# One pass less for the residual base: h times (1 + root) plus shift on ScalarE

### What does this kernel compute?

```python
h = patches @ W.T + b + pos
n = (h - mean(h)) / sqrt(var(h) + 1e-5)          # layernorm without weights
x = (n - mean(n)) * rsqrt(var(n) + 1e-5) * ln_w + ln_b
h = h + n + (mamba2(x) * sigmoid(x @ gate_w + gate_b)) @ out_w + out_b
h = h + moe(layernorm(h))
```

### What does the change do?

ScalarE scales h by 1 + root where it scaled by root, so that h is in its result. GpSimd makes 1 + root from the four roots after its power (98x4 elements), and in the step `base` adds the output bias alone. The overwriting of h by the next group's embedding waits for ScalarE's activations and no longer for GpSimd. GpSimd's power waits for ScalarE's reading of the roots of the group before, a wait it had through `base` before.

```diff
+        root1 = sb("root1", [H, TILES])
+        root1_done = Count(sem("one_plus_root_done"), 1)
...
             def norm1(g):
                 pool.wait_ge(roots_asked.sem, roots_asked.at(g, 1))
+                if g:
+                    pool.wait_ge(normed.sem, normed.at(g, 0))
                 gp.tensor_tensor(roots[:, :], roots_in[:, :], power[0:H, :], ALU.pow).then_inc(roots_done.sem, 1)
+                pool.wait_ge(roots_done.sem, roots_done.at(g, 1))
+                gp.tensor_tensor(root1[:, :], roots[:, 0:TILES], ones[0:H, 0:TILES], ALU.add).then_inc(root1_done.sem, 1)
 
             def add_base(g):
                 pool.wait_ge(normed.sem, normed.at(g, 1))
-                flat = [t[:, :, :].rearrange("p j n -> p (j n)") for t in (base, h1)]
-                gp.tensor_tensor(flat[0], flat[0], flat[1], ALU.add).then_inc(pool_front.mark(), 1)
-                pool.wait_ge(pool_front.sem, pool_front.now())
                 gp.tensor_tensor(base[:, :, :], base[:, :, :], outb.unsqueeze(1).to_broadcast([H, TILES, MODEL]),
                                  ALU.add).then_inc(base_ready.sem, 1)
...
             def norm_residual(g):
                 act.wait_ge(shift_ready.sem, shift_ready.at(g, 1))
+                act.wait_ge(root1_done.sem, root1_done.at(g, 1))
...
                 for j in range(TILES):
-                    ins = A(base[:, j, :], h1[:, j, :], ACT.Identity, bias=small[:, 4, j:j + 1], scale=roots[:, j:j + 1])
+                    ins = A(base[:, j, :], h1[:, j, :], ACT.Identity, bias=small[:, 4, j:j + 1], scale=root1[:, j:j + 1])
...
             def embed(g, s):
                 if s == 0:
-                    if base_ready.any(g, 0):
-                        dve.wait_ge(base_ready.sem, base_ready.at(g, 0))
+                    if normed.any(g, 0):
+                        dve.wait_ge(normed.sem, normed.at(g, 0))
```

More of the change, by code:

```diff
@@ L387, in build @@
         act_front = Chain(sem("act_front_step"))
-        pool_front, pool_back = Chain(sem("pool_front_step")), Chain(sem("pool_back_step"))
+        pool_back = Chain(sem("pool_back_step"))
         def walk(steps):
```

### What did one profiled run look like?

How to read it: one execution, slowest core, us unless ns; L and a number is a source line. 1 busy time by engine, 2 the same in 40 slices (tenths; PEclk the granted TensorE clock), 3 DMA queues, 4 the chain that set the end, 5 groups by cost and what they waited for, 6 DMA issues and landing times. The chain is left out here.

```text
span 572.9 us, 12621 instructions; the slowest of 8 cores (568.9 to 574.0 us)
## 1 busy us (share of the span) xinstructions
PE 508.2 (89%) x4437; PEld 362.2 (63%) x4437; DVE 492.0 (86%) x1249; ACT 358.6 (63%) x909; POOL 314.9 (55%) x348
## 2 busy tenths in 40 slices
PE   1967587799899999999999999999999998999985
PEld 1945354755668566866667666856686666665654
DVE  3779989779799999999999999989999999977553
ACT  2157387458664975777585966587558758655421
POOL 8557355413863585538734874376634655483422
PEclk9959669869999999999999999999999999999989
DMA  8645020000001200030002100120000000000100
GB/s 233 228 137 132 11 86 0 23 1 2 2 1 36 93 1 2 6 122 2 2 1 69 60 1 2 43 87 1 2 25 20 3 2 21 23 3 0 37 8 24
DMA packets 9734, 22.20 MB, mean 39 GB/s; under 512 B 1382, under 2 KB 4582, under 8 KB 9672
## 3 DMA queue, kind: packets, MB, share of 16 engines
q1 hardware_dynamic: 9672, 21.41, 12.4%
HBM read 16.59 MB, written 2.41 MB: 33 GB/s over the span
## 5 line engine op out<-in xcount | busy, mean ns | idle before, releaser
L572 POOL TENSOR_TENSOR resth_lo<-fh,resth_hi 128x8 f16<-128x8 f32 x96 | 29.4, 307 | 118.1 <-ACT fh_hi L771 118.0
L574 POOL TENSOR_TENSOR fh_lo<-fh,fh_hi 128x384 f16<-128x384 f32 x96 | 89.0, 927 | 0.0
L1010 DVE SCALAR_TENSOR_TENSOR conv<-xpad,cols,conv 128x392 f32<-128x392 f32 x96 | 84.7, 884 | 2.3
L763 ACT ACTIVATE ft<-gate 128x392 f32<-128x392 f32 x96 | 47.3, 493 | 54.8 <-PE gate L1544 53.1
L1562 PE MATMUL down<-down_hi,fh_hi 128*128 128x192 f16 x288 | 71.6, 248 | 10.2 <-DVE acc L1237 9.5
L1214 DVE SCALAR_TENSOR_TENSOR ft<-ft,gate 128x392 f32<-128x392 f32 x96 | 53.5, 557 | 24.0 <-ACT ft L763 23.6
L1564 PE MATMUL down<-down_hi,fh_lo 128*128 128x192 f16 x288 | 71.1, 247 | 0.0
L1563 PE MATMUL down<-down_lo,fh_hi 128*128 128x192 f16 x288 | 71.1, 247 | 0.0
L1223 DVE TENSOR_TENSOR fh<-ft,up 128x392 f32<-128x392 f32 x96 | 52.6, 548 | 0.5
L1320 PE MATMUL mix<-tok_hi,pat_hi 128*98 128x192 f16 x192 | 37.9, 261 | 14.6 <-ACT pat_hi L600 11.9
L771 ACT ACTIVATE fh_hi<-fh 128x384 f16<-128x384 f32 x96 | 49.4, 515 | 0.0
(11 more groups left out here) (298 smaller groups left out, 1785.3 us busy)
## 6 DMA issues: line engine op xcount, KB each, us to landing
patches<-in_patches SPq DMA_DIRECT2D x16, 588.0 KB, 6.4
out<-acc SPq DMA_DIRECT2D x8, 288.0 KB, 2.2
ft<-in_experts_gate SPq DMA_DIRECT2D x2, 384.0 KB, 3.6
fh<-in_experts_up SPq DMA_DIRECT2D x2, 384.0 KB, 3.7
acc<-h SPq DMA_DIRECT2D x8, 73.5 KB
conv<-in_tok_w SPq DMA_DIRECT2D x1, 576.0 KB, 3.8
y<-in_out_weights SPq DMA_DIRECT2D x1, 576.0 KB, 13.1
zb<-in_w SPq DMA_DIRECT2D x1, 547.0 KB, 10.1
```

The lines of the kernel that those rows point to most:

```text
L574: gp.tensor_tensor(fh_lo[:, e % 2, k, :], fh[:, (t - 1) % 2, 0:MAIN], fh_hi[:, e % 2, k, :], ALU.subtract).then_inc(flo_ready.sem, 1)
L763: A(ft[:, t % 2, :], gate_ps[t % 2][:, 0:T], ACT.Tanh, scale=0.5).then_inc(ft_ready.sem, 1)
L1010: ins = V.scalar_tensor_tensor(out, xpad[:, k, :, tap:tap + TOKENS], col["conv_w"][:, TAPS * k + tap:TAPS * k + tap + 1], out, ALU.mult, A ...
```

### How long did it take before?

| what | value |
|---|---|
| time, median of 3 (lowest to highest) | 575.24 us (574.97 to 576.43) |
| the profiled execution's own time | 575.95 us |
| its span on the slowest core, core 0 (the page's header) | 574.0 us (572.9) |
| spans of the eight cores | 568.9 to 574.0 us |
| granted TensorE clock, die 0 / die 1 | 0.951 / 0.951 |
| busy: PE, DVE, ACT, POOL | 508.2, 492.0, 358.6, 314.9 us |
| HBM, mean over the span | 33 GB/s |

### What was predicted before the run?

VectorE and TensorE, both busy some 96% of the time, were taken to set the pace together. Of 5.5 us VectorE time saved, a little under half reaches the end: 575.2 - 2.4 = 572.8 us, range 569.8 to 575.6.

### Faster or slower?

Change in run time: -0.66%.

| | before | after |
|---|---|---|
| median of 4 runs (lowest to highest) | 575.26 us (574.97 to 576.43) | 571.62 us (571.14 to 572.38) |
| ratio, 95% interval | | 0.9934 (0.9920 to 0.9948) |
| the profiled execution's own time | 575.95 us | 571.32 us |
| busy: DVE, POOL, PE, mean of the eight cores | 491.6, 313.8, 507.6 us | 484.7, 299.1, 506.1 us |

A forecast was written before the change was run, and what follows sets the result against it.

The forecast's parts named there:

- The mechanism: At the turn's end, each wide GpSimd add holds one VectorE instruction with SBUF operands until about the add's own end.
- VectorE's time: VectorE's saving over the whole kernel: 4.7 us from bs plus some from the prologue, say 5.5 us.
- at least five of eight: 4.7 us, with some more from collisions of the prologue: The second collision, on bs at the turn's end, disappears: 0.94 us per group in at least five of eight groups.
- A little under half of it reaches the end: TensorE is as busy as VectorE, so part of the 5.5 us becomes VectorE idle time; the end gets 2.4 us.
- The eight adds of 1: Tiny GpSimd adds behind the powers, estimated at well under 0.5 us each; ScalarE's wait for them is met long before.
- The earlier release of h: Brings nothing: h's overwrite at 305.05 shows no idle time before it, 1.4 us after the second add's end.
- The way to the other side: VectorE, 0.9 us ahead, is held by GpSimd's low-part subtractions in each group; 577.5 us. Slower by over 0.3%: chance 0.10.

### Why the prediction held for the time, and where it missed the place

The change takes one of two wide GpSimd adds per group away. A hold is meant here as the time by which a VectorE instruction is longer while such an add runs. bs is a product at the end of a group's front, cs the one behind it, a tap one step of the convolution; a reading pass is a wide GpSimd instruction that reads SBUF.

- **The time.** Forecast 572.8 us (569.8 to 575.6) with 0.60 on faster by over 0.3%; measured 571.62 us, 0.66% faster.
- **The mechanism: right.** The claim was that each of the two adds holds one VectorE instruction with SBUF operands until about its own end, and that one add fewer is one hold fewer. With the new form and one idle reading pass put back, the kernel took 573.80 us (the kernel before, run beside it, 575.9), over half of the gain lost; with fills of about the same length in that place, which read nothing, it took 571.54 us, nothing lost. Softplus, norm, tap and bs instructions all show it; bs went from 1.49 to 0.56 us in five groups. The Trainium skill, SBUF — State Buffer, section "Who interferes with whom", states that a VectorE instruction with two SBUF inputs contends with a GpSimd instruction that reads SBUF and not with one that only writes it. The traces agree: three taps took 1.94 us beside the fills and 4.69 beside two reading passes.
- **VectorE's time: too small.** Forecast 5.5 us less work, measured 6.8 us less busy time (491.6 to 484.7, mean of the eight cores). Of it 3.7 us are bs in groups 3 to 6, 2.6 us lie before group 3 and 0.5 us in the last stretch, where bs gives 0.93 and other instructions take 0.4 more.
- **The place: wrong.** The step that failed is "at least five of eight: 4.7 us, with some more from collisions of the prologue": the sum was drawn from bs in the five later groups, and 0.8 us were left for the start, where VectorE saved 2.6. In four of these five groups the 0.93 us are lost in full. VectorE reaches the second half of the embedding's add 0.9 us sooner and waits there 0.9 us for TensorE's product, and from bs to that add it is 3.06 us before and after. Only the last group, which no embedding follows, keeps them. The larger part of the gain comes from groups 0 to 2: a softplus step (1.44 us), a norm step (0.44) and a tap (1.15, less 0.39 of a new wait). With the new form in groups 0 to 2 alone the kernel was 2.5 us faster than before, with it in groups 3 to 7 alone 1.2 us.
- **"A little under half of it reaches the end": near by luck.** That part of VectorE's saving would turn into idle time behind TensorE was right. The end got 3.6 of VectorE's 6.8 us. But the halving was meant as a discount on every group. In truth the early groups and the last one pass on nearly all of it and groups 3 to 6 nothing: two errors, the prologue set too small and the middle too large, cancelled.
- **Small terms.** The eight adds of 1 took 0.20 us each, under the 0.5 allowed. The earlier release of h was given nothing, and in both traces the first half of the embedding's add shows no idle time before it. With an idle reading pass put back, the kernel, which keeps that release, still lay 1.5 us under the kernel before; that pass was 0.34 us shorter than the removed add, and the holds under it were shorter by 1.2 us in all in the groups that count.
- **The way to the other side** (VectorE, now early, is held elsewhere in every group, and the kernel ends at 577.5 us) didn't occur after the change. A hold can move so: with fills ahead of the bias add, it moved from a tap to cs, which took 2.22 us.

The main cause of the 3.6 us is thus eight GpSimd passes over SBUF fewer, each of which held one VectorE instruction for 0.4 to 1.4 us. What counts is that four of the eight, in groups 0, 1, 2 and 7, lay where VectorE went on with little or no new wait; the other four gave their 0.93 us back in a wait for TensorE.

What stays open is what else paces the middle turns, the 60.7 us from one group to the next. With 1.95 us of matmuls per turn left out, a turn became only 0.9 us shorter, and the rest went into waits of TensorE.

### What carries over to other kernels?

Where VectorE instructions with two SBUF inputs take two or three times their usual time, look at which GpSimd pass runs beside them, and add up the time of the reading passes: moving an add from GpSimd into a ScalarE instruction's scale, as here, or trading it for something that doesn't read SBUF, gives VectorE back a hold. Then follow VectorE from the freed instruction to its next wait on another engine. If a wait of the same size appears there, as in the middle groups here, the stretch gains nothing; price the first groups, the last one and the middle apart.

### What did the runs show of the hardware?

Even a small instruction is held as long as a wide one: a step on 98x24 elements took 1.61 us beside a GpSimd pass of 1.99 us, and 0.17 without. Where reading passes follow each other closely, VectorE mostly gets one instruction in between them: three passes from 53.59 to 59.45 us held two taps and the softplus step. Not always: with an idle reading pass put back, and with fills in its place, one tap of group 0 waited through two passes in a row, in each of the eight cores. On core 0 these two taps were:

```profile
55.12 3.65 DVE L1017 SCALAR_TENSOR_TENSOR conv<-xpad,cols,conv 128x392 f32<-128x392 f32 x1
...
55.91 3.37 DVE L1019 SCALAR_TENSOR_TENSOR conv<-xpad,cols,conv 128x392 f32<-128x392 f32 x1
```

So it is the time of the passes that VectorE loses, and not a fixed amount per pass. Instructions that take one input from PSUM weren't held: `rl`, a product out of TensorE's result, took 0.15 us inside the run of the second add, which lasts from 301.65 to 303.66 us:

```profile
301.92 0.15 DVE L1171 TENSOR_TENSOR rl<-mix,cols 128x9 f32<-128x9 f32 x1
```

Two SBUF inputs are not a condition in every case. With fills ahead of the bias add, that add met a TENSOR_SCALAR with a single SBUF input (`rs` plus 1) in 8 places of the eight cores, and it took 1.67 us each time in place of 0.17. The first three rows below are one such place, group 3 of core 0; the last two are of group 7, where the add met cs:

```profile
237.96 0.56 DVE L1046 SCALAR_TENSOR_TENSOR cs<-convt,conv 64x392 f32<-64x392 f32 x1
237.97 2.22 POOL L536 TENSOR_TENSOR base<-base,rowc 98x768 f32<-98x768 f32 x1
238.55 1.67 DVE L1190 TENSOR_SCALAR rs<-rs 128x9 f32<-128x9 f32 x1
...
479.89 1.82 POOL L536 TENSOR_TENSOR base<-base,rowc 98x768 f32<-98x768 f32 x1
479.91 2.22 DVE L1046 SCALAR_TENSOR_TENSOR cs<-convt,conv 64x392 f32<-64x392 f32 x1
```

They also show that GpSimd is held as VectorE is. Where cs was under way 0.01 us before the bias add, cs took its usual 0.56 us and the add 2.22; where the add was 0.02 us ahead, the add took 1.82 us and cs 2.22. In groups 3 to 7 of the eight cores cs was spared 8 times, each time ahead of the add or within 0.001 us of it, and held 32 times, each time at least 0.015 us behind it. In the kernel before, the bias add, which follows right behind another reading pass, took a median of 2.01 us; after the change, alone, 1.81.
